# A sort on VectorE: sequence lanes go from eight to two to one, ScalarE takes half of an exchange, the search has shorter last rounds

**Profiler page.** The page is one execution under the profiler, slowest core; times in us unless marked ns, Lnnn a source line. Parts: engine busy times, 40 slices in busy tenths (PEclk is TensorE's granted clock), DMA queues, the critical chain, the costliest instruction groups (busy, mean ns, idle before and its releaser), DMA issues.

```text
span 460.9 us, 5148 instructions
## 1 busy us (share of the span) xinstructions
PE 419.8 (91%) x1636; PEld 279.7 (61%) x1636; DVE 402.1 (87%) x785; ACT 260.2 (56%) x398; POOL 260.0 (56%) x123
## 2 busy tenths in 40 slices
PE   2889998999869999999999999988569999999995
PEld 2564457546647777777777777766326565565553
DVE  5996686489989999999999999999999689997772
ACT  4218753233867787788778877775534334442420
POOL 0000218300027998899888988885647765776652
PEclk9989999999959999999999999999969999999998
DMA  8733000000059444444445777400059996991003
GB/s 251 300 111 112 1 0 2 0 1 0 1 142 242 164 183 183 184 183 182 183 182 228 274 266 263 156 0 1 1 186 318 313 313 240 344 333 52 0 1 91
DMA packets 26221, 69.01 MB, mean 150 GB/s; under 512 B 2769, under 2 KB 11601, under 8 KB 25426
## 3 DMA queue, kind: packets, MB, share of 16 engines
q1 hardware_dynamic: 21696, 66.56, 40.4%
q10 hardware_dynamic: 4498, 2.12, 1.6%
HBM read 37.21 MB, written 29.36 MB: 144 GB/s over the span
## 4 chain that ended last, share of the span: by engine, by line
DVE 52%; PE 36%; issue 7%; POOL 2%; ACT 1%; DMA 1%; SPq 0%; DVEq 0%; ACTq 0%; POOLq 0%
PE keys_ps L1703 10%; DVE keys_ps L1159 6%; DVE keys L1163 5%; DVE keys_ps L1160 5%; DVE keys L1162 5%; PE keys_ps L1551 4%; PE keys_ps L1697 3%; DVE keys_ps L1141 3%; PE keys_ps L1699 3%; PE keys_ps L1698 3%; DVE keys L1142 2%; PE keys_ps L1417 2%; POOL hid_lo L592 2%; DVE xn L898 2%; PE wide_ps L1527 2%
## 5 line engine op out<-in xcount | busy, mean ns | idle before, releaser
L576 POOL TENSOR_TENSOR held<-silu,gate 128x1024 f32<-128x1024 f32 x56 | 134.5, 2407 | 31.5 <-ACT gate L784 27.2
L592 POOL TENSOR_TENSOR hid_lo<-hid,hid_hi 128x1024 fp32r<-128x1024 f32 x31 | 73.7, 2383 | 42.0 <-ACT hid_hi L832 42.0
L781 ACT ACTIVATE silu<-wide_ps,cols_sb 128x1024 f32<-128x1024 f32 x64 | 71.6, 1119 | 32.7 <-PE wide_ps L1636 32.7
L784 ACT ACTIVATE gate<-wide_ps,cols_sb 128x1024 f32<-128x1024 f32 x64 | 71.6, 1118 | 17.1 <-PE wide_ps L1636 17.1
L832 ACT ACTIVATE hid_hi<-hid 128x1024 fp32r<-128x1024 f32 x31 | 32.8, 1058 | 71.4 <-DVE hid L1329 67.4
L1703 PE MATMUL keys_ps<-hid,wdown_sb 128*128 128x512 f32 x132 | 64.3, 613 | 7.5 <-DVE hid L1329 7.5
L1329 DVE TENSOR_TENSOR hid<-back,wide_ps 128x1024 f32<-128x1024 f32 x49 | 57.9, 1214 | 9.9 <-issue 7.3
L1634 PE MATMUL wide_ps<-h2hi,wup_hi 128*128 128x512 f32 x128 | 57.2, 447 | 2.1 <-ACT probt L744 2.1
L1634 PE MATMUL wide_ps<-h2hi,wgate_hi 128*128 128x512 f32 x128 | 51.3, 401 | 0.0
L1636 PE MATMUL wide_ps<-h2lo,wup_hi 128*128 128x512 f32 x128 | 51.0, 399 | 0.0
L1635 PE MATMUL wide_ps<-h2hi,wup_lo 128*128 128x512 f32 x128 | 50.9, 398 | 0.0
(11 more groups left out here) (258 smaller groups left out, 839.4 us busy)
## 6 DMA issues: line engine op xcount, KB each, us to landing
spill<-held SPq DMA_DIRECT2D x52, 512.0 KB, 2.6
back<-spill SPq DMA_DIRECT2D x52, 512.0 KB, 4.5
x_sb<-in_x SPq DMA_DIRECT2D x8, 256.0 KB, 5.1
tabi_sb<-in_tabi SPq DMA_DIRECT2D x1, 2048.0 KB, 11.0
gated<-probt SPq DMA_DIRECT2D x4, 512.0 KB, 7.5
out_y<-res ACTq DMA_DIRECT2D x16, 128.0 KB, 2.0
w_raw<-in_wup SPq DMA_DIRECT2D x1, 1024.0 KB, 4.7
w_raw<-in_wgate SPq DMA_DIRECT2D x1, 1024.0 KB, 6.9
```

The lines of the kernel that those rows point to most:

```text
L576: nc.gpsimd.tensor_tensor(product_at(q).rearrange("p s c -> p (s c)"), silu[:, q % 2], gate[:, q % 2], ALU.mult).then_inc(pair_made, 1)
L592: nc.gpsimd.tensor_tensor(hid_lo[:, j % 2], hid[:, q % RING], hid_hi[:, j % 2].bitcast(F32), ALU.subtract).then_inc(low_made, 1)
L781: nc.scalar.activation(silu[:, q % 2], wide_ps[0][:, :], ACT.Silu, bias=cols_sb[:, V_UP + k:V_UP + k + 1]).then_inc(silu_ready, 1)
L784: nc.scalar.activation(gate[:, q % 2], wide_ps[1][:, :], ACT.Identity, bias=cols_sb[:, V_GATE + k:V_GATE + k + 1]).then_inc(gate_kept, 1)
```

**Timings so far.**

- time, median of 3: 462.08 us (461.94 to 463.24)
- the profiled execution, its time: 462.67 us
- its span in the profile: 460.9 us
- TensorE busy: 419.8 us (91%)
- VectorE busy: 402.1 us (87%)
- ScalarE busy: 260.2 us (56%)
- GpSimd busy: 260.0 us (56%)
- mean granted TensorE clock: 0.972 of full speed

**Reference program.**

```python
def grouped_routing_scores(router_scores):         # [4096 tokens, 64 experts], after a softmax
    T, En = router_scores.shape
    Tq = T // 64
    order = jnp.argsort(-router_scores, axis=0)
    sorted_vals = jnp.take_along_axis(router_scores, order, axis=0)
    group_score = sorted_vals.reshape(Tq, 64, En).sum(axis=1)
    _, top_flat = jax.lax.top_k(group_score.reshape(-1), Tq * 16)
    gmask = jnp.zeros((Tq * En,), bool).at[top_flat].set(True).reshape(Tq, En)
    mask_sorted = jnp.broadcast_to(gmask[:, None, :], (Tq, 64, En)).reshape(T, En)
    mask = jnp.zeros((T, En), bool).at[order, jnp.arange(En)[None, :]].set(mask_sorted)
    fs = jnp.where(mask, router_scores, 0.0)
    return fs / (fs.sum(axis=-1, keepdims=True) + 1e-6)

up = einsum('td,edh->teh', xt, Wup) + bup           # 64 experts of width 32
gate = einsum('td,edh->teh', xt, Wgate) + bgate
out = einsum('teh,ehd->td', silu(up) * gate * fs[:, :, None], Wdown) + fs @ bdown
```

**Change tried.** After the eight-lane merges the sequences are no longer laid out one behind the other at once. `merge_into` leaves the last eight-lane merge in SBUF, `merge_lanes` takes two halves of the lanes as the operands of the next merge and writes them as two lanes, two merges run so, and a second `merge_lanes` goes from two lanes to one. In the exchange between partition halves VectorE copies the first half of the columns and ScalarE the second, after unit 49. The first six search rounds have 16 trials (the first starts at 1), the last two have 8, and the counts move from positions 117 to 127 of TensorE's queue to 113 to 124. The exponents of the softmax have a buffer for each of the four groups, where there were two. The table load for `Silu` comes after the last `keep_probs`, one `keep_y` moves, and one filler matmul takes the place of two.

```diff
+PAIR_WIDE = 2
-COUNT_AFTER = (117, 118, 120, 121, 123, 124, 126, 127)
+COUNT_AFTER = (113, 115, 116, 118, 119, 121, 122, 124)
+SWAP_AFTER = 49
-SHIFTS = (27, 23, 19, 15, 11, 7, 3, 0)
+SHIFTS = (26, 22, 18, 14, 10, 6, 3, 0)
+TRIALS = (16, 16, 16, 16, 16, 16, 8, 8)
-KEEP_BUSY = 2
+KEEP_BUSY = 1
...
             keep_y(0)
+            keep_y(2)
             imaginary(6)
             imaginary(7)
-            keep_y(2)
...
                 act.wait_ge(max_ready, g + 1)
-                if g >= 2:
-                    act.wait_ge(prob_ready, g - 1)
...
-                    ins = nc.scalar.activation(logit[:, g % 2, j, :], logit_bank[g][:, E * j:E * (j + 1)], ACT.Exp,
+                    ins = nc.scalar.activation(logit[:, g, j, :], logit_bank[g][:, E * j:E * (j + 1)], ACT.Exp,
...
             keep_probs(2)
+            keep_probs(3)
             load_table(ACT.Silu)
-            keep_probs(3)
...
             for q in range(UNITS):
                 factors(q)
+                if q == SWAP_AFTER:
+                    act.wait_ge(half_sorted, 1)
+                    nc.scalar.copy(swapped[0:E, HT // 2:], keys_ps[E:P, HT // 2:]).then_inc(swapped_act, 1)
+                    nc.scalar.copy(swapped[E:P, HT // 2:], keys_ps[0:E, HT // 2:]).then_inc(swapped_act, 1)
...
+            def merge_into(m, w, mem):
+
+                sv, pv = (t[:, :].rearrange("p (r l) -> p r l", l=w) for t in (mem, keys_ps))
+                top = 2 * m - 1
+                v.tensor_copy(sv[:, 0:1], pv[:, 0:1])
+                v.tensor_tensor(sv[:, 1:top:2], pv[:, 1:top:2], sv[:, 2:top:2], ALU.max)
+                link(v.tensor_tensor(sv[:, 2:top:2], pv[:, 1:top:2], sv[:, 2:top:2], ALU.min))
+
+            def merge_lanes(m, w, lanes, mem, mem_out):
+
+                src = mem[:, :].rearrange("p (r n u l) -> p n u r l", n=lanes // w // 2, u=2, l=w)
+                at = [t[:, :].rearrange("p (n u r l) -> p n u r l", u=2, r=m, l=w) for t in (keys_ps, mem_out)]
+                link(v.tensor_copy(at[0][:, :, 1], src[:, :, 1]))
+                a, b = src[:, :, 0], at[0][:, :, 1]
+                v.tensor_tensor(at[0][:, :, 0], a, b, ALU.max)
+                link(v.tensor_tensor(at[1][:, :, 1], a, b, ALU.min))
...
+            merge_into(m // 2, WIDE, keys)
+            merge_lanes(m, PAIR_WIDE, WIDE, keys, swapped)
+            merge_steps(m, PAIR_WIDE, swapped)
+            merge_last(m, PAIR_WIDE, swapped)
+            m *= 2
+            merge_first(m, PAIR_WIDE, swapped[:, :], keys_ps[:, :], keys_ps[:, :], swapped[:, :])
+            merge_steps(m, PAIR_WIDE, swapped)
+            merge_into(m, PAIR_WIDE, swapped)
+            m *= 2
+            merge_lanes(m, 1, PAIR_WIDE, swapped, keys)
+            merge_steps(m, 1, keys)
...
-            v.tensor_copy(swapped[0:E, :], keys_ps[E:P, :])
-            link(v.tensor_copy(swapped[E:P, :], keys_ps[0:E, :]))
+            dve.sem_inc(half_sorted, 1)
             half = HT // 2
+            v.tensor_copy(swapped[0:E, 0:half], keys_ps[E:P, 0:half])
+            link(v.tensor_copy(swapped[E:P, 0:half], keys_ps[0:E, 0:half]))
             for mem, cols in ((keys, slice(0, half)), (keys_ps, slice(half, HT))):
+                if mem is keys_ps:
+                    dve.wait_ge(swapped_act, 2)
```

More of the change, by code:

```diff
@@ L139, in round_bits @@
     for r, s in enumerate(SHIFTS):
-        width = (SHIFTS[r - 1] if r else 31) - s
-        bits[r] = np.minimum(np.arange(RATIO), 2 ** width - 1).astype(np.int32) << s
+        first = 1 if r == 0 else 0
+        bits[r, :TRIALS[r]] = (np.arange(TRIALS[r]) + first).astype(np.int32) << s
     return np.ascontiguousarray(np.broadcast_to(bits.reshape(1, -1), (P, bits.size)))
@@ L228, in build @@
         h2lo = put(stage(r_yf), "h2lo", [P, TOK], F32R)
-        logit = put(stage(r_vf), "logit", [P, 2, 8, E])
+        logit = put(stage(r_vf), "logit", [P, AH, 8, E])
         s = stage(r_freq)
@@ L395, in build @@
         kept_ready = sem("kept_ready")
+        half_sorted = sem("half_sorted")
+        swapped_act = sem("swapped_act")
         kept_hi_ready = sem("kept_hi_ready")
@@ L1104, in normalise @@
                     ins = v.scalar_tensor_tensor(
-                        out=prob[:, g:HT // P:AH, h, :], in0=logit[:, g % 2, 4 * h:4 * h + 4, :], scalar=1.0 - 2.0 * h,
+                        out=prob[:, g:HT // P:AH, h, :], in0=logit[:, g, 4 * h:4 * h + 4, :], scalar=1.0 - 2.0 * h,
                         in1=sm[:, g, 3, 4 * h:4 * h + 4].unsqueeze(2).broadcast_to([P, 4, E]),
@@ L1152, in merge_pairs, with merge_step @@
                 link(v.tensor_tensor(b, a, b, ALU.min))
-            def merge_step(m, d, w):
+            def merge_step(m, d, w, mem):
                 sv, pv = (t.rearrange("p (n r) -> p n r", r=2 * m * w)[:, :, d * w:(2 * m - d) * w].rearrange(
-                    "p n (q a h l) -> p n q a h l", a=2, h=2, l=d * w // 2) for t in (keys[:, :], keys_ps[:, :]))
+                    "p n (q a h l) -> p n q a h l", a=2, h=2, l=d * w // 2) for t in (mem[:, :], keys_ps[:, :]))
                 a, b = pv[:, :, :, 0, 1], sv[:, :, :, 1, 1]
@@ L1163, in merge_step, with merge_last @@
                 link(v.tensor_tensor(b, a, b, ALU.min))
-            def merge_last(m, w):
-                sv, pv = (t.rearrange("p (n u r) -> p n u r", u=2, r=2 * m * w) for t in (keys[:, :], keys_ps[:, :]))
+            def merge_last(m, w, mem):
+                sv, pv = (t.rearrange("p (n u r) -> p n u r", u=2, r=2 * m * w) for t in (mem[:, :], keys_ps[:, :]))
                 si, pi = (t[:, :, :, w:(2 * m - 1) * w].rearrange("p n u (q a l) -> p n u q a l", a=2, l=w)
@@ L1177, in merge_last, with merge_steps @@
                 link(v.tensor_tensor(a, a, b, ALU.max))
+            def merge_steps(m, w, mem):
+                d = m // 2
+                while d > 1:
+                    merge_step(m, d, w, mem)
+                    d //= 2
+            def merge_into(m, w, mem):
[4 more added lines that the diff above has]
+                link(v.tensor_tensor(sv[:, 2:top:2], pv[:, 1:top:2], sv[:, 2:top:2], ALU.min))
@@ L1179, in _ @@
             merge_pairs(WIDE)
             m = 2
[L1181 to L1210, removed]
-                m *= 2
@@ new lines, in _ @@
+            while 2 * m * WIDE <= HT:
+                merge_first(m, WIDE, keys[:, :], keys_ps[:, :], keys_ps[:, :], keys[:, :])
+                merge_steps(m, WIDE, keys)
+                if 2 * m * WIDE < HT:
+                    merge_last(m, WIDE, keys)
+                m *= 2
+            merge_into(m // 2, WIDE, keys)
[3 more added lines that the diff above has]
+            m *= 2
@@ L1260, in _ @@
                 last = r == len(SHIFTS) - 1
-                step = bits_sb[:, RATIO * r:RATIO * (r + 1)]
+                n = TRIALS[r]
+                step = bits_sb[:, RATIO * r:RATIO * r + n]
                 if r >= 1:
-                    link(v.tensor_tensor(cand[:, :].bitcast(I32), low.bitcast(I32).broadcast_to([P, RATIO]), step,
+                    link(v.tensor_tensor(cand[:, 0:n].bitcast(I32), low.bitcast(I32).broadcast_to([P, n]), step,
                                          ALU.bitwise_or))
[L1265 to L1268, removed]
+                trial = cand[:, 0:n] if r >= 1 else step.bitcast(F32)
+                link(v.tensor_tensor(cmp[:, 0:n, :], gsum.unsqueeze(1).broadcast_to([P, n, NG]),
+                                     trial.unsqueeze(2).broadcast_to([P, n, NG]), ALU.is_ge))
+                v.tensor_reduce(cnt[:, 0:n], cmp[:, 0:n, :], AX.X, ALU.add).then_inc(cmp_done, 1)
                 positive(r)
@@ L1272, in _ @@
                 dve.wait_ge(cnt_mm, r + 1)
-                link(v.scalar_tensor_tensor(out=hit, in0=bank[0][:, 0:RATIO], scalar=float(GROUPS),
+                link(v.scalar_tensor_tensor(out=hit[:, 0:n], in0=bank[0][:, 0:n], scalar=float(GROUPS),
                                             in1=trial, op0=ALU.is_ge, op1=ALU.mult))
-                link(v.tensor_reduce(tau[:, :] if last else low, hit, AX.X, ALU.max))
+                link(v.tensor_reduce(tau[:, :] if last else low, hit[:, 0:n], AX.X, ALU.max))
             smallest(len(SHIFTS) - 1)
@@ L1643, in count @@
                 pe.wait_ge(cmp_done, r + 1)
-                mm(bank[0][:, 0:RATIO], ones, cnt[:, :], start=True, stop=True).then_inc(cnt_mm, 1)
+                mm(bank[0][:, 0:TRIALS[r]], ones, cnt[:, 0:TRIALS[r]], start=True, stop=True).then_inc(cnt_mm, 1)
             def up_gate(q):
```

**Effect.** The kernel now needs 0.62% less time.

The kernel after takes 459.22 us (median of 9 runs, 458.66 to 461.39), the kernel before 462.72 us (median of 9, 461.94 to 463.24). The ratio is 0.9938, with a 95% interval of 0.9923 to 0.9953: about 2.9 us less. (It is not the quotient of the two medians, which lie 3.5 us apart.) The profiled execution took 458.69 us, the second lowest of the nine, with a span of 456.9 us where it was 460.9 us.

The account below looks back on a forecast made before the run. VectorE's sort and TensorE's products were taken to share the limit, then VectorE's uncovered tail. VectorE gains 3.6, 2.3, about 1 and 0.7 us, 6 to 7.5 earlier; about 6 survive: 462.1 - 6 = 456.0 us, range 453.0 to 459.3.

Parts of the forecast that it names:

- The step that failed: From VectorE's threshold to the kernel's end: of VectorE's 6 to 7.5 us, about 6 us survive.
- The sum: VectorE's savings of some 3.6, another 2.3, about 1 and 0.7 us, making it 6 to 7.5 us earlier.
- the last link: At the first split unit, after the last count: it still hangs on the last eviction, GpSimd's product and weight split.
- From the start of the sort to the exchange: VectorE's relayout passes and smallest merge steps get shorter, one 1.2 us copy is added: some 3.6 us less.
- the exchange and its first use: Half of the two 2.29 us exchange copies goes from VectorE to ScalarE: another 2.3 us less on VectorE.
- TensorE restarted: After the last count: counts three half-units sooner let VectorE's tail run under the last products, restart some 7 us earlier.
- ScalarE's copies: In the exchange: TensorE loses up to 2 us, since ScalarE's slack of about 0.5 us per unit can't hide 2.3.
- waits for counts: In TensorE's queue during the search: some of its 4.2 us of waits is saved.
- The later rounds: VectorE's search rounds with 8 trials: about 1 us less.
- The exponents and the table load: Ahead of the sort: free exponents give VectorE 0.7 us, the later table load saves TensorE about 1.3 us.

Follow-up runs that it names:

- sort and search alone: The kernel after with the four changes ahead of the sort taken back (filler matmul, keep_y, exponent buffers, Silu table load): 462.39 us, ratio to the kernel before 0.9987.

**Why the prediction was wrong.**

The direction was right. The forecast was 6 us less, 456.0 us; measured were 459.22 us, at the edge of the stated range of 453.0 to 459.3, and a ratio of 0.9938, about 2.9 us less.

**The main cause.** In the traces VectorE's masking came 8.2 us earlier (332.89 to 324.72 us), but the first split unit, from which TensorE runs on to the end, only 3.9 us (345.57 to 341.66). The 4.3 us between were lost because VectorE's work moved under instructions of GpSimd that it cannot run beside. The two maskings took 3.54 us instead of 1.41, beside GpSimd's product of unit 62; the low part of the kept scores (what their rounded high part leaves over) took 2.78 us instead of 0.69, beside GpSimd's split of the down weights. Each of these VectorE instructions reads two operands from SBUF. With one wait that put the weight split behind the third masked product the low part took 0.69 us again and the kernel 458.25 us (ratio 0.9901 against 0.9938, about 1.7 us less; 1.0 us by the medians). Before the change GpSimd's last products ran beside the search, whose large instructions read at most one operand from SBUF and were not stretched; finishing the threshold sooner moved two-operand SBUF work onto them. One such meeting was there before the change already, and on the chain that ended last: the first two masked products took 4.32 us beside the weight split, and 2.36 us in a run in which nothing of GpSimd's ran beside them. In the Trainium skill, "SBUF — State Buffer", section "Who interferes with whom", one finds: "A DVE instruction with two SBUF inputs contends with a GpSimd instruction that reads SBUF", that the port pair which they share is an exclusive lock, and that issue order decides who blocks. The traces agree: the low part began at 332.76 us and ended at 335.54, 0.55 us after the weight split ended at 334.99.

The collisions are not the whole of the miss. In the run with the weight split later and GpSimd's product of unit 62 cut to 8 columns, neither the maskings nor the first low part was stretched, and the first split unit came at 339.11 us, 6.5 us earlier than before (0.8 of it because the sort began that much earlier in this trace than in that of the kernel after). The kernel still took 458.46 us: TensorE waited 2.70 us ahead of its third unit and 2.44 us ahead of the first split unit, the granted clock was 0.50 of full speed behind these waits, and from the first to the last split pass it took 111.4 us, where the kernel before took 108.8. So in the runs moving these collisions away did not bring 456 us either.

**The step that failed.** The sum let about 6 of VectorE's 6 to 7.5 us (its terms add up to 7.6) survive the tail, with the tail's instructions at their durations of before. It named the first split unit as the last link, rightly, and let it hang on GpSimd's product and weight split, but priced these as time on GpSimd alone, not as time in which VectorE stands too. The first split unit came 3.9 us earlier, not 6. It also took for granted that what is won at the first split unit reaches the end; in the run that won 6.5 us there it did not.

**What was right.** From the start of the sort to the exchange VectorE took 3.4 us less (155.4 to 152.0 us), forecast 3.6; the exchange and its first use took 2.1 us less (7.0 to 4.9), forecast 2.3. In the Trainium skill, the same page, section "Door 1: The DMA port swizzle", a note says that accesses which each open a new 16-byte line of SBUF pay for it; the trace agrees, with 1.11 us for 508 single elements a step of 16 bytes apart and 0.69 us for pairs, though the other operand lies in PSUM and no run here tells the two apart. TensorE restarted 6.0 us earlier, forecast some 7, but this is in part luck: with sort and search alone it restarted 4.2 us earlier (337.74 to 333.51 us), and the rest came from edits that the sum had not priced. It lost 1.5 us at ScalarE's copies, forecast up to 2, and its waits for counts fell from 4.2 to 1.9 us.

**Terms that were missed or mis-sized.** The later rounds were priced at 1 us; from first compare to threshold the search took 21.33 us instead of 21.52. The counts lie eleven half-units apart in TensorE's queue instead of ten, and VectorE waits 0.65 us for the last of them, where it waited for none before. The exponents and the table load were priced at 0.7 and 1.3 us; put on top of sort and search alone they brought nothing (0.9984 against 0.9987). The single filler matmul and the earlier eviction (`keep_y`, by ScalarE) were not priced at all. They start the inverse transform 1.7 us earlier (82.05 to 80.32 us), and on top of sort and search alone they took the ratio from 0.9987 to 0.9938 (0.9911 to 0.9966), that of the whole change. That does not make them the source of most of the gain: all four changes ahead of the sort, alone, brought 0.17% with 1.0004 in the interval, sort and search alone 0.13% with 1.0000 at its edge, and both together 0.62%. Which of the two carried the gain, and whether they truly bring more together than their sum, these intervals leave open.

**What stays open.** The traced executions nearly add up (first split unit 1.7 us earlier by the parts ahead of the sort alone, 2.1 by sort and search alone, with 0.4 of this from a sort that began earlier for no reason in the code, 3.9 by both), but the timed ratios at their middle values do not (0.17%, 0.13%, 0.62%). Executions of one kernel differ by up to 5.7 us, and the traces of sort and search alone and of the whole change are of executions among the fastest of theirs. In the run with sort and search, one filler matmul and the earlier eviction the times fall in two groups, and the trace of an upper one shows the clock falling a second time around the wait for the first split unit, at a cost of 1.6 us. That this makes the other upper times is not shown: the mean granted clock of whole executions does not tell the groups apart (0.977 to 0.985 in the upper, 0.981 to 0.985 in the lower).

**What to carry to other kernels.**

When an engine's chain gets shorter, redraw what runs beside its tail: instructions that never met before may exclude each other, and the earlier start is paid back as a longer instruction, which a list of waits does not show. Look for the same instruction at a longer duration and for what GpSimd does at that moment; one wait that puts a GpSimd instruction with slack later can return more than it costs. Price the small edits ahead of everything too: in the traces they shifted the sort by 2.0 us and the first split unit by 1.7, though the timed gain of these edits alone stayed unclear.

**What the runs showed of the hardware.**

- The stretch follows GpSimd's instruction: with the weight split 4 us later the first low part took 0.69 us, and the second, beside the split, 1.92 us. Transfers do not stretch it: before the change it took 0.69 us while the DMA engines were 96% busy. GpSimd is held as well: the split took 3.26 us where it began while a masked product still ran, 2.38 us where none did.
- An earlier restart of TensorE need not help. With GpSimd's product of unit 62 cut short TensorE restarted 4.4 us earlier than in the kernel after (327.35 against 331.74 us), at full clock (0.8 us of this from an earlier sort), but behind waits of 2.70 and 2.44 us the granted clock was 0.50, and from the first split pass to the last it took 2.2 us longer than with the weight split moved alone.
